# Global attention: maxima in half pairs on three banks of PSUM, probabilities on two pairs

## The diff under test

In the first 42 probs steps (`paired`) the exponentials alternate between the pairs 0-1 and 2-3. The 42 max steps from number 22 on (`SPLIT`) take one bank for each of their two matmuls, in turn from banks 4, 5 and a spare one: bank 6 or 7, whichever accumulates nothing at that step. Each of the halves has its own signal, its own reduction of 512 columns and its own release. The other users of banks in that stretch ("pre", "qk", "val", "shift") all start at bank 4. Since the accumulators have other writers now, they are claimed too.

```diff
-        l1_bank, turn = {}, 0
+        SPLIT = range(LEAD, 16 * BATCH)
+        l1_bank, turn, half_turn, g = {}, 0, 0, -1
         for what, b, i in l1_steps():
-            if what in ("pre", "qk", "val", "max", "shift", "probs", "rpre", "route", "rank", "row", "s_up"):
+            if what == "probs":
+                g = 16 * b + i
+            paired = 0 <= g < 16 * BATCH - LEAD
+            if what == "max" and 16 * b + i in SPLIT:
+                spare = 6 if g % 16 in (0, 1, 11, 12, 13, 14, 15) else 7
+                l1_bank[what, b, i] = tuple((4, 5, spare)[(half_turn + j) % 3] for j in range(2))
+                half_turn += 2
+            elif what == "probs" and paired:
+                l1_bank[what, b, i] = 2 * (i % 2)
+            elif paired and what in ("pre", "qk", "val", "shift"):
+                l1_bank[what, b, i] = 4
+            elif what in ("pre", "qk", "val", "max", "shift", "probs", "rpre", "route", "rank", "row", "s_up"):
                 l1_bank[what, b, i] = 2 * (turn % 3)
                 turn += 1
...
# VectorE, what == "max"
+                    if 16 * b + i in SPLIT:
+                        for j in range(2):
+                            v.wait_ge(T["d_mm"], 2 * (16 * b + i) + j + 1)
+                            d.tensor_reduce(mneg[b % 2][:, 2 * i + j:2 * i + j + 1], bank(l1_bank[what, b, i][j]),
+                                            AX.X, ALU.max, negate=True).then_inc(T["mx"], 1)
...
# TensorE, values1
                 if kt == 0:
-                    if b:
-                        pe.wait_ge(T["att"], b)
-                    else:
-                        claim((6 + hg,))
+                    claim((6 + hg,), (T["at_sb"], 2 * b + hg + 1))
...
# TensorE, what == "max"
+                    for j, n in enumerate((n0, n1)):
+                        if m in SPLIT:
+                            claim((n,), (T["mx"], 2 * m + j + 1))
                         q0 = ((i % 2) * 2 + j) * P
-                        last = mm(bank(n0 + j), qst[b][0:KS, h, q0:q0 + P], kst[b][0:KS, h, :], start=True, stop=True)
-                    last.then_inc(T["d_mm"], 1)
+                        last = mm(bank(n), qst[b][0:KS, h, q0:q0 + P], kst[b][0:KS, h, :], start=True, stop=True)
+                        if m in SPLIT:
+                            last.then_inc(T["d_mm"], 1)
...
# TensorE, what == "end"
                     for hg in range(2):
-                        pe.wait_ge(T["at_sb"], 2 * b + hg + 1)
+                        claim((6 + hg,), (T["att"], b + 1))
```

More of the change, by code:

```diff
@@ L1303, in l1 @@
                 if what == "max":
-                    v.wait_ge(T["d_mm"], 16 * b + i + 1)
                     if b >= 2 and i == 0:
                         v.wait_ge(T["ms_mm"], b - 1)
-                    d.tensor_reduce(mneg[b % 2][:, 2 * i:2 * i + 2], bank(l1_bank[what, b, i], of=2)
-                                    .rearrange("p (q t) -> p q t", q=2), AX.X, ALU.max, negate=True).then_inc(T["mx"], 1)
+                    if 16 * b + i in SPLIT:
[3 more added lines that the diff above has]
+                                            AX.X, ALU.max, negate=True).then_inc(T["mx"], 1)
+                    else:
+                        v.wait_ge(T["d_mm"], 2 * (16 * b + i + 1))
+                        d.tensor_reduce(mneg[b % 2][:, 2 * i:2 * i + 2], bank(l1_bank[what, b, i], of=2)
+                                        .rearrange("p (q t) -> p q t", q=2), AX.X, ALU.max, negate=True).then_inc(T["mx"], 2)
                 if what == "shift":
@@ L1730, in l1 @@
                 if what == "max":
-                    n0 = l1_banks(what, b, i, (T["mx"], 16 * b + i + 1))
+                    m, h = 16 * b + i, i // 2
                     if i == 0:
                         pe.wait_ge(st_in[b], 16 * 2 * len(RUNS))
-                    h = i // 2
-                    for j in range(2):
-                        q0 = ((i % 2) * 2 + j) * P
-                        last = mm(bank(n0 + j), qst[b][0:KS, h, q0:q0 + P], kst[b][0:KS, h, :], start=True, stop=True)
-                    last.then_inc(T["d_mm"], 1)
+                    if m in SPLIT:
+                        n0, n1 = l1_bank[what, b, i]
+                    else:
+                        n0 = l1_banks(what, b, i, (T["mx"], 2 * (m + 1)))
+                        n1 = n0 + 1
+                    for j, n in enumerate((n0, n1)):
+                        if m in SPLIT:
+                            claim((n,), (T["mx"], 2 * m + j + 1))
+                        q0 = ((i % 2) * 2 + j) * P
+                        last = mm(bank(n), qst[b][0:KS, h, q0:q0 + P], kst[b][0:KS, h, :], start=True, stop=True)
+                        if m in SPLIT:
+                            last.then_inc(T["d_mm"], 1)
+                    if m not in SPLIT:
+                        last.then_inc(T["d_mm"], 2)
                 if what == "shift":
                     n0 = l1_banks(what, b, i, (T["ms_sb"], b + 1))
-                    pe.wait_ge(T["mx"], 16 * (b + 1))
+                    pe.wait_ge(T["mx"], 32 * (b + 1))
                     tr(ps[0:H1 * NT, n0 * BANK:n0 * BANK + P], mneg[b % 2][:, :], ident[:, :]).then_inc(T["ms_mm"], 1)
```

## The program it belongs to

```python
def _L1_attn_ref(x, Wq, bq, Wk, bk, Wv, bv, gamma, beta):
    ...
    q = (xn @ Wq + bq).reshape(B, S, H, dk).transpose(0, 2, 1, 3)
    k = (xn @ Wk + bk).reshape(B, S, H, dk).transpose(0, 2, 1, 3)
    v = (xn @ Wv + bv).reshape(B, S, H, D).transpose(0, 2, 1, 3)
    scores = jnp.einsum('bhsd,bhtd->bhst', q, k) / jnp.sqrt(jnp.asarray(dk, x.dtype))
    p = jax.nn.softmax(scores, axis=-1)
    att = jnp.einsum('bhst,bhtd->bhsd', p, v)
    out = att.reshape(S, B, D, H).sum(axis=-1).reshape(B, S, D)
    return out
x = x + _L1_attn_ref(_layernorm(x, axis=-1), ...)
```

## The kernel as it stood

| | |
|---|---|
| median of 3 runs | 663.17 us (659.15 to 841.28) |
| the profiled execution, its own time | 662.36 us |
| its span | 660.5 us |
| busy over the span | PE 88%, DVE 78%, ACT 55%, POOL 46% |
| L1307 DVE, maxima of two banks, 64 times | 1221 ns each, 77.3 us |
| L911 ACT, exponentials of two banks, 64 times | 1024 ns each, 63.2 us |
| PE's share of the chain that ended last | 65% |

### One profiled run, no edit

The page is one execution under the profiler, slowest core; times in us unless marked ns, Lnnn a source line. Parts: engine busy times, 40 slices in busy tenths (PEclk is TensorE's granted clock), DMA queues, the critical chain, the costliest instruction groups (busy, mean ns, idle before and its releaser), DMA issues.

```text
span 660.5 us, 14407 instructions
## 1 busy us (share of the span) xinstructions
PE 580.5 (88%) x5382; PEld 342.9 (52%) x5382; DVE 516.8 (78%) x919; ACT 366.4 (55%) x586; POOL 300.6 (46%) x254
## 2 busy tenths in 40 slices
PE   3667988899999999999999978887999989998994
PEld 2335555566766766666667647542223224464442
DVE  5886787998888798898888954788777776677883
ACT  0234363577567566574775773422575667744882
POOL 4455453656355545545563841432020002162786
PEclk9879798999999999999999999996799999999998
DMA  8303000101010101001010117070958325315441
GB/s 265 92 17 121 18 18 17 26 17 26 18 34 9 34 18 26 18 18 26 17 27 18 34 39 169 1 147 20 220 176 214 98 96 178 101 45 121 68 50 11
DMA packets 33297, 44.03 MB, mean 67 GB/s; under 512 B 9248, under 2 KB 24652, under 8 KB 32460
## 3 DMA queue, kind: packets, MB, share of 16 engines
q1 hardware_dynamic: 29260, 40.99, 23.8%
q0 software_dynamic: 3968, 2.12, 2.5%
HBM read 27.54 MB, written 8.41 MB: 54 GB/s over the span
## 4 chain that ended last, share of the span: by engine, by line
PE 65%; DVE 16%; ACT 7%; issue 6%; POOL 4%; DMA 0%; DVEq 0%; POOLq 0%; ACTq 0%
PE ps L1570 5%; PE ps L1617 5%; PE ps L1648 4%; PE ps L1518 4%; PE ps L1555 4%; PE ps L1503 4%; PE ps L1626 4%; PE ps L1589 4%; PE ps L1509 3%; PE ps L1504 3%; PE ps L1753 3%; PE ps L1840 3%; DVE mneg L1307 3%; PE ps L1545 2%; ACT region_r L911 2%
## 5 line engine op out<-in xcount | busy, mean ns | idle before, releaser
L675 POOL TENSOR_TENSOR rnorm<-ssum_c,neg_half 128x16 f32<-128x16 f32 x32 | 94.7, 2960 | 102.2 <-DVE ssum_c L1078 100.8
L683 POOL TENSOR_TENSOR region_r<-region_b,region_w 128x512 f32<-128x512 f32 x60 | 77.8, 1318 | 45.2 <-DVE region_b L1083 44.8
L1307 DVE TENSOR_REDUCE mneg<-ps 128x2 f32<-128x1024 f32 x64 | 77.3, 1221 | 18.7 <-PE ps L1737 17.6
L911 ACT ACTIVATE region_r<-ps 128x1024 f32<-128x1024 f32 x64 | 63.2, 1024 | 34.6 <-PE ps L1753 34.5
L804 ACT ACTIVATE region_w<-ps 128x1024 f32<-128x1024 f32 x32 | 32.8, 1026 | 58.8 <-PE ps L1504 57.7
L1617 PE MATMUL ps<-region_w 128*114 128x512 f32 x96 | 46.3, 604 | 6.9 <-ACT region_w L821 6.9
L1503 PE MATMUL ps<-region_w,hT 128*128 128x512 f32 x64 | 38.1, 679 | 14.6 <-DVE region_b L1083 13.5
L780 ACT ACT_TABLE_LOAD x39 | 50.0, 1283 | 1.4 <-PEq L1987 0.7
L640 POOL TENSOR_TENSOR var_eps<-mv,eps 128x4 f32<-128x4 f32 x20 | 4.4, 222 | 98.4 <-DVE mv L1020 98.4
L767 POOL DMA_INDIRECT out<-region_r x24 | 38.1, 1586 | 18.7 <-DMA out<-xr 11.5
L1083 DVE TENSOR_TENSOR region_b<-ps,rnorm 128x1024 f32<-128x1024 f32 x32 | 39.1, 1222 | 8.4 <-POOL rnorm L675 7.5
(11 more groups left out here) (287 smaller groups left out, 1423.2 us busy)
## 6 DMA issues: line engine op xcount, KB each, us to landing
region_w<-in_wx SPq DMA_DIRECT2D x16, 768.0 KB, 4.7
region_b<-region_w SPq DMA_DIRECT2D x56, 130.0 KB, 2.3
parts_dram<-region_b SPq DMA_DIRECT2D x6, 384.0 KB, 2.6
xs_dram<-region_w SPq DMA_DIRECT2D x1, 1548.0 KB, 6.8
region_w<-in_wqkv SPq DMA_DIRECT2D x2, 768.0 KB, 8.9
pts<-xs_dram SPq DMA_DIRECT2D x24, 64.0 KB, 2.0
region_w<-parts_dram SPq DMA_DIRECT2D x3, 384.0 KB, 6.7
region_b<-parts_dram SPq DMA_DIRECT2D x3, 384.0 KB, 7.3
```

The costliest lines, as they stand in the source:

```text
L675: g.tensor_tensor(rnorm[:, :], ssum_c[n % 2][:, :], neg_half[:, :], ALU.pow).then_inc(S["rnormed"], 1)
L683: g.tensor_tensor(dst, src, tab, ALU.mult).then_inc(S["rot_bb"], 1)
L911: act_(dst, bank(l1_bank[what, b, i], of=2), ACT.Exp).then_inc(T["ex"], 1)
L1307: d.tensor_reduce(mneg[b % 2][:, 2 * i:2 * i + 2], bank(l1_bank[what, b, i], of=2) .rearrange("p (q t) -> p q t", q=2), AX.X, ALU.max, neg ...
```

## Expected

TensorE set the pace, stalling once per pattern; after the change VectorE would limit it. Of 82 us, 21 patterns at 0.3 us give 6.5, less 2.5 coming back: net gain 4 us, so 659 us, range 653 to 665.

## Timing with the edit

New time over old: 1.0061, so slower.

The changed kernel takes 665.35 us (median of 20 runs, 662.67 to 671.31), the kernel before 661.31 us (median of 20; one of them took 841.28 us, the others 658.64 to 664.25). The ratio is 1.0061, 95% interval 1.0047 to 1.0074: 4.0 us slower, where 4 us faster were forecast. (The 659 us of the forecast started from 663.17, the median of the first three runs.) The profiled execution took 665.98 us, its span is 664.2 us.

A forecast was written before the change was run, and what follows sets the result against it.

The forecast's parts named there:

- The stall in the pattern: Second max step of each two-step pattern waits 0.40 us for an exponential; separate pairs free it, 3.25 us becoming 2.85.
- VectorE would be the limit: In each pattern, four halved reductions take 2.77 us, some 2.9 with gaps, so VectorE limits it at about 2.9 to 2.95.
- 21 patterns at 0.3 us, 6.5 us: Across the 42 shared steps, each two-step pattern keeps a gain of 0.3 us, 6.5 us over 21 patterns.
- Part of it comes back: Projections taking banks 4 and 5 from the maxima cost 2.5 us: two qk about 1 each, val and two ends about 0.3 each.
- The rival named in the prediction: Single-bank handshakes make VectorE and TensorE wait in every pattern, which stays 3.25 us; shared bank 4 costs 4 us more: 667 us.

## Review

### Why the prediction was wrong

**The main cause.** The changed kernel is 4.0 us slower (665.35 against 661.31, ratio 1.0061, interval 1.0047 to 1.0074) because the steps outside the repeating pattern of two steps claim banks that have just been filled, and TensorE, which runs in order, stands still until VectorE has worked its way through to that bank: 2.8 us at the first probs step, 2.3 at two shifts, 1.2 at an end, 1.0 at qk, 1.0 behind val, 0.8 at pre, 0.7 behind the other end. Of the 3.7 us between the two profiled spans 2.6 came in this stretch, from the last unchanged max step to the last end; 0.4 stood there before it began, and 0.7 came behind it, by a cause that stays open. Two runs show it from both sides. With the halves and the spare bank kept, and only the banks of the single steps pre, val and shift and the order of the two pairs of banks of the probs steps chosen so that most claims no longer meet a bank just filled, the kernel took 660.66 us, ratio 0.9998 (0.9978 to 1.0018) to the kernel before. And the old loop, with only its first probs step, pre, qk and shifts put on the pair just filled, took 668.31 us, ratio 1.0106 (1.0083 to 1.013).

**The stall in the pattern: right.** It was said that the second max step of each pattern waits 0.40 us for an exponential and would be freed. It is: its distance from the probs step before fell from 0.84 to 0.43 us, and the pattern from 3.25 to 2.93 us, inside the forecast 2.9 to 2.95.

**Why the pattern stops at 2.93: the reason was wrong.** It was said that VectorE would be the limit, since four reductions of half the width take 0.69 us each, 2.77 together. Each does take 0.68, but four in a row took 2.48 us from start to end, where two whole ones took 2.51: they overlap. VectorE was still idle 0.44 us in each pattern, waiting for TensorE. What remains is on TensorE: the values now start 0.62 us behind the max step instead of 0.53, because the second half of that max step waits for the reduction that frees its bank (its load of weights stood idle for 0.41 us until then). So 0.41 us came in and 0.09 went out.

**21 patterns at 0.3 us, 6.5 us: too many.** Set side by side step by step, from probs step 6 on, the two traces show that the stretches with nothing but the pattern gave 1.05, 1.38, 0.98 and 1.30 us, 4.7 in all. Before step 6 the changed kernel won back 1.9 of the 2.27 us that it had lost at the first probs step, while it worked off the queue of reductions, and not all of that is gain of the pattern.

**"Part of it comes back", 2.5 us in all: this is the step that failed.** The prediction charged the steps outside the pattern with two qk steps of about 1 us and with val and two ends at 0.3 us each; that is 2.9 us, put down as 2.5, and there is only one qk step between the shared steps. By the starts in the two traces the steps of this list cost about 3.0 us: 0.6 at qk, 1.6 at the first end and val, 0.8 at the second end (each of these figures is net of what the steps beside it gained). So its sum was near, though not its parts: qk came once, and val and the ends, priced at 0.3 us, waited 1.0, 1.2 and 0.7. What failed is what stood at nothing: the first probs step cost 2.3 us, pre 1.1 and the two shifts 1.3 each, 5.9 us in all. Each of these pays the way through the reductions queued ahead of it. The first probs step is a matter of one index: whole pairs in turn had ended on pair 0-1, and the new order began on pair 0-1. From step 6 on the changed kernel lost 2.18 us although its patterns gave 4.7, so the exceptions cost 6.9 us there, and 2.27 us came at the first probs step, most of them won back. The rival named in the prediction (the pattern stays at 3.25 us, single banks make the engines wait for each other, and the shared bank 4 costs 4 us more) gave a near time, 667 us, but its pattern is not what the trace shows: 2.93 us.

**What each repair brings: not wholly settled.** With nothing but the order of the two pairs of the probs steps swapped the kernel took 663.8 us, ratio 1.0049 (1.0026 to 1.0071), which can't be told apart from the 1.0061 of the change, though in the trace the 2.8 us of waiting had fallen to 0.5. TensorE's clock changes near that place from run to run. Only the sum of the repairs is shown by times. With pre, val and the shifts merely put in turn it took 665.57 us (1.0082, 1.0069 to 1.0095), and with the pairs swapped as well 665.6 us (1.0076, 1.006 to 1.0092): in both traces one shift held the bank that the next values needed, for 2.1 us. The kernel at 660.66 us differs from the last of these only in where the turn stands after qk. And that kernel doesn't beat the one before: qk, the two ends and the values behind a shift still waited 1.4, 1.2, 0.5 and 0.9 us in its trace, and the 0.8 us that it gained from step 6 on are less than its interval. Behind the last end the changed kernel lost another 0.7 us. The four traces with halves and repairs lose 0.6 to 1.0 us there as well, counted to the last matmuls, and the old loop with its single steps on busy banks 0.2, so this part came with the change and not with the banks of the single steps; 0.4 us of it stand before one matmul that waits for VectorE (1.14 for 0.76 us). Its cause is open.

### What to carry to other kernels

When a loop's buffers are dealt out anew, price the steps that happen once as carefully as the ones that repeat: the entry, and every visitor that borrows a buffer. List for each of them who filled its buffer last and who wants it next; a rotation over buffers that nobody else uses answers both by itself, and a fixed buffer answers neither. On an engine that runs in order, a claim of the buffer just filled costs the time until its reader is through, here 0.7 to 2.8 us against 0.32 us gained in a pattern.

### What the runs showed of the hardware

- Reductions of 128x512 from PSUM last 0.68 us each, but four in a row took 2.48 us, 0.62 each, where two of 128x1024 took 2.51. In this loop halving them cost VectorE nothing.
- TensorE's granted clock fell behind one stall and not behind another like it. In the two kernels in which one shift held the bank of the next values and TensorE idled 2.1 us for it, the clock stood at 0.64 and 0.65 from 486 to 490 us, and at 0.50 and 0.93 in the next 4 us; in the changed kernel, which idled 1.4 us at the same shift, it stayed at 1.00. But the length of the stall alone does not decide: the old loop with its single steps on busy banks idled 1.36 us at qk and was granted 0.87 and 0.71 in the windows from 478 to 486 us, while one of the two kernels above idled 1.45 us at the same step and kept 1.00. 0.50 is the lower of the clock's two levels, 1.2 GHz. In the kernel that stood at 0.50 the stall of 2.1 us was followed by a loss of another 3.3 us. The Trainium skill says, in "TensorE: Matmul & The Clock Gate", section "What's actually happening", that the gate passes either half or all of the clock's pulses according to how busy TensorE has been; the values between 0.50 and 1.00 are then means over both levels, which fits these windows.
- From one probs step to the next, with a max step between them (four matmuls of 512 columns), it was 0.88 us in both kernels, 0.22 us for each. The Trainium skill gives, in the same page's section "Wait — 56ns, not 53.3ns?", 215.7 ns from start to start at full clock for such matmuls back to back; the trace agrees within 2%.
